# A recommendation tower on one core: a second rows buffer with gathers in the head, and a second parted chunk of layer 1

### What does this kernel compute?

```python
e = jnp.stack([tbl_0[ids[:, 0]], ..., tbl_31[ids[:, 31]]], axis=1)      # 512 x 32 x 32
x0 = prev = e
for W in (filter_0, filter_1):                                          # 1024 x 128, 4096 x 128
    z = jnp.einsum('bhd,bmd->bhmd', x0, prev)
    z = z.reshape(b, h * m, d)
    cur = jax.nn.relu(jnp.einsum('bpd,pn->bnd', z, W[0]))
    prev = cur
    outs.append(cur)
z = jnp.sum(jnp.concatenate(outs, axis=1), axis=-1)                     # 512 x 256
h = jnp.concatenate([z, dense_ctx], axis=1)
h = jnp.maximum(h @ W_top1 + b_top1, 0.0)
h = jnp.maximum(h @ W_top2 + b_top2, 0.0)
y = h @ W_top3
```

### What does the change do?

A second buffer takes the gathered rows of every other batch tile, so that ten gathers of batch tile 1 are issued on GpSimd ahead of the first unit; the first four units then issue four gathers each in place of eight, six, six and six. Chunk 1 is parted like chunk 0: VectorE makes its product in the bank `cur_ps` while that is idle (step 3), ScalarE rounds it to the upper half (step 4), VectorE subtracts for the lower half (step 6), and TensorE contracts it with three f32r matmuls at step 15. The product of chunks 0 and 1 becomes two of half the width. The f32 chunks 2 and 3 move from steps 11 and 13 to steps 12 and 14, and chunk 2, now the first into `cur_ps`, waits for both halves of chunk 1. The halves of the filter are made for two chunks.

```diff
+
+PRODUCTS = [(0, 1), (1, 2), (2, CHUNKS), (LAST, LAST + 1)]
+NPR = len(PRODUCTS)
+PARTED = 2
...
-AT_PRODUCT = [2, 5, 8]
-AT_LAYER1 = {9: 1, 11: 2, 13: 3, 16: 0, 18: LAST}
-AT_PART, AT_PART_F0 = 5, 6
+AT_PRODUCT = [2, 3, 5, 8]
+AT_LAYER1 = {12: 2, 14: 3, 15: 1, 16: 0, 18: LAST}
+AT_UPPER, AT_LOWER, AT_PART_F0 = [6, 4], 6, 6
...
 GATHERS = [(2, 4), (2, 2), (2, 2), (2, 2), (2, 2), (2, 0), (2, 2), (2, 2)]
-GATHERS_FIRST = [(4, 4), (4, 2), (4, 2), (4, 2), (2, 2), (2, 0), (2, 2), (2, 2)]
+
+GATHERS_AHEAD = 10
+GATHERS_FIRST = [(2, 2), (2, 2), (2, 2), (2, 2), (2, 2), (2, 0), (2, 2), (2, 2)]
...
-        rows = sb("rows", [P, FIELDS, COLS])
+        rows_tiles = [sb(f"rows{t}", [P, FIELDS, COLS]) for t in range(2)]
+        rows = rows_tiles[0]
...
-        zq_hi = sb("zq_hi", [P, W], f32r)
-        zq_lo = sb("zq_lo", [P, W], f32r)
-        f0q_hi = sb("f0q_hi", [P, FEATS], f32r)
-        f0q_lo = sb("f0q_lo", [P, FEATS], f32r)
+        zq_hi = [sb(f"zq_hi{c}", [P, W], f32r) for c in range(PARTED)]
+        zq_lo = [sb(f"zq_lo{c}", [P, W], f32r) for c in range(PARTED)]
+        f0q_hi = sb("f0q_hi", [P, PARTED, FEATS], f32r)
+        f0q_lo = sb("f0q_lo", [P, PARTED, FEATS], f32r)
...
                 pool.indirect_dma_start(
-                    out=rows[:, h, :], out_offset=None, in_=tables[h],
+                    out=rows_tiles[t % 2][:, h, :], out_offset=None, in_=tables[h],
...
+            for h in range(GATHERS_AHEAD):
+                gather(h, 1)
...
-                h = 0 if t == 0 else sum(sum(n) for n in GATHERS[EARLY:])
+                h = GATHERS_AHEAD if t == 0 else sum(sum(n) for n in GATHERS[EARLY:])
...
-                                pool.wait_ge(permuted, 2 * to + 2)
+                                pool.wait_ge(permuted, 2 * to + 2 if to > 1 else 3)
...
-                if c == 1 and not first:
+                if c == PARTED and not first:
                     pe.wait_ge(z1_added, unit)
                     pe.wait_ge(lo_done, unit)
                     pe.wait_ge(hi_done, unit)
-                if c == 0 and not first:
+
+                    pe.wait_ge(zq_hi_done[1], unit)
+                    pe.wait_ge(zq_lo_done[1], unit)
+                if c < PARTED and not first:
                     pe.wait_ge(f0q_lo_done, 1)
-                    pe.wait_ge(zq_hi_done, unit)
-                    nc.tensor.matmul(cur_ps[:, :], f0q_hi[:, :], zq_hi[:, :], start=False, stop=False)
-                    nc.tensor.matmul(cur_ps[:, :], f0q_lo[:, :], zq_hi[:, :], start=False, stop=False)
-                    pe.wait_ge(zq_lo_done, unit)
-                    nc.tensor.matmul(cur_ps[:, :], f0q_hi[:, :], zq_lo[:, :], start=False, stop=False)
+                    pe.wait_ge(zq_hi_done[c], unit)
+                    nc.tensor.matmul(cur_ps[:, :], f0q_hi[:, c, :], zq_hi[c][:, :], start=False, stop=False)
+                    nc.tensor.matmul(cur_ps[:, :], f0q_lo[:, c, :], zq_hi[c][:, :], start=False, stop=False)
+                    pe.wait_ge(zq_lo_done[c], unit)
+                    nc.tensor.matmul(cur_ps[:, :], f0q_hi[:, c, :], zq_lo[c][:, :], start=False, stop=False)
                 elif c < LAST:
-                    part = [lo_c <= c < hi_c for lo_c, hi_c in PARTS].index(True)
-                    pe.wait_ge(products, unit * NP + part + 1)
+                    part = [lo_c <= c < hi_c for lo_c, hi_c in PRODUCTS].index(True)
+                    pe.wait_ge(products, unit * NPR + part + 1)
                     nc.tensor.matmul(cur_ps[:, :], f0[:, c, :], z[:, c, :],
-                                     start=(c == (0 if first else 1)), stop=False)
+                                     start=(c == (0 if first else PARTED)), stop=False)
...
-            def upper_part(unit):
-                act.wait_ge(products, unit * NP + 1)
+            def upper_part(unit, c):
+                act.wait_ge(products, unit * NPR + c + 1)
                 act.wait_ge(cur_done, unit)
-                nc.scalar.copy(zq_hi[:, :], z[:, 0, :]).then_inc(zq_hi_done, 1)
+                nc.scalar.copy(zq_hi[c][:, :], z[:, 0, :] if c == 0 else cur_ps[:, :]).then_inc(zq_hi_done[c], 1)
...
             def permute(a, b, t=0):
                 nc.scalar.copy(x_tiles[t % 2][:, a:b, :, :].rearrange("p g j h -> p (g j) h"),
-                               rows[:, :, a * J:b * J].rearrange("p h d -> p d h")).then_inc(permuted, 1)
+                               rows_tiles[t % 2][:, :, a * J:b * J].rearrange("p h d -> p d h")).then_inc(permuted, 1)
...
-                lo_c, hi_c = PARTS[part]
-                dve.wait_ge(b_loaded[part], unit * n)
+                lo_c, hi_c = PRODUCTS[part]
+                load = [a <= lo_c < b for a, b in PARTS].index(True)
+                dve.wait_ge(b_loaded[load], unit * n)
                 dve.wait_ge(a_copied, unit)
-                if lo_c == LAST:
+                if lo_c == 1:
+
+                    dve.wait_ge(z1_added, unit)
+                    nc.vector.tensor_tensor(cur_ps[:, :], a_ps[:, :], b_rows[:, 1, :], ALU.mult).then_inc(products, 1)
+                elif lo_c == LAST:
...
+            def lower_part(unit):
+                dve.wait_ge(zq_hi_done[1], unit)
+                nc.vector.tensor_tensor(zq_lo[1][:, :], cur_ps[:, :], zq_hi[1][:, :].bitcast(f32),
+                                        ALU.subtract).then_inc(zq_lo_done[1], 1)
...
                         if look and q in AT_PRODUCT:
                             product(unit + 1, AT_PRODUCT.index(q))
+                        if look and q == AT_LOWER:
+                            lower_part(unit + 1)
...
                             dve.wait_ge(f0_folded, 2)
-                            nc.vector.tensor_copy(f0q_hi[:, :], f0[:, 0, :]).then_inc(f0q_hi_done, 1)
+                            nc.vector.tensor_copy(f0q_hi[:, :, :], f0[:, 0:PARTED, :]).then_inc(f0q_hi_done, 1)
                         if unit == 0 and q == AT_PART_F0 + 4:
                             dve.wait_ge(f0q_hi_done, 1)
-                            nc.vector.tensor_tensor(f0q_lo[:, :], f0[:, 0, :], f0q_hi[:, :].bitcast(f32),
+                            nc.vector.tensor_tensor(f0q_lo[:, :, :], f0[:, 0:PARTED, :], f0q_hi[:, :, :].bitcast(f32),
```

More of the change, by code:

```diff
@@ L226, in tower @@
         products = sem("products")
-        zq_hi_done = sem("zq_hi_done")
-        zq_lo_done = sem("zq_lo_done")
+        zq_hi_done = [sem(f"zq_hi{c}_done") for c in range(PARTED)]
+        zq_lo_done = [sem(f"zq_lo{c}_done") for c in range(PARTED)]
         f0q_hi_done = sem("f0q_hi_done")
@@ L293, in spread @@
                 here, stored, copied, made, loads_done = [v if first else sp.to_reg(v) for v in (
-                    unit, unit * 32, unit - 1, unit * NP, unit * (16 * REP) - 16 * REP)]
+                    unit, unit * 32, unit - 1, unit * NPR, unit * (16 * REP) - 16 * REP)]
                 if not first:
@@ L355, in _ @@
                 turn(nc.gpsimd.tensor_copy, c).then_inc(turned[1], 1)
+            for h in range(GATHERS_AHEAD):
+                gather(h, 1)
             def lower_part(unit):
-                pool.wait_ge(zq_hi_done, unit)
-                nc.gpsimd.tensor_tensor(zq_lo[:, :], z[:, 0, :], zq_hi[:, :].bitcast(f32),
-                                        ALU.subtract).then_inc(zq_lo_done, 1)
+                pool.wait_ge(zq_hi_done[0], unit)
+                nc.gpsimd.tensor_tensor(zq_lo[0][:, :], z[:, 0, :], zq_hi[0][:, :].bitcast(f32),
+                                        ALU.subtract).then_inc(zq_lo_done[0], 1)
             def add_up(unit, u, pair, tiles=2):
@@ L405, in transpose @@
                 pe.wait_ge(permuted, need)
-                pe.wait_ge(products, unit * NP)
+                pe.wait_ge(products, unit * NPR)
                 pe.wait_ge(hi5_done, unit)
@@ L562, in copy_a @@
                 nc.scalar.copy(a_ps[:, :], a_rows[:, :]).then_inc(a_copied, 1)
-            def upper_part(unit):
-                act.wait_ge(products, unit * NP + 1)
+            def upper_part(unit, c):
+                act.wait_ge(products, unit * NPR + c + 1)
                 act.wait_ge(cur_done, unit)
-                nc.scalar.copy(zq_hi[:, :], z[:, 0, :]).then_inc(zq_hi_done, 1)
+                nc.scalar.copy(zq_hi[c][:, :], z[:, 0, :] if c == 0 else cur_ps[:, :]).then_inc(zq_hi_done[c], 1)
             def hi5(unit):
-                act.wait_ge(products, unit * NP + NP)
+                act.wait_ge(products, unit * NPR + NPR)
                 nc.scalar.copy(zp[:, :], a_ps[:, :]).then_inc(hi5_done, 1)
@@ L653, in body @@
                             evacuate(unit + 2)
-                        if look and q == AT_PART:
-                            upper_part(unit + 1)
+                        if look and q in AT_UPPER:
+                            upper_part(unit + 1, AT_UPPER.index(q))
                         if look and q == AT_HI5:
@@ L710, in first_product @@
                 made = nc.vector.tensor_tensor(dst, y_flat[c], a_first[:, :], ALU.mult)
```

(6 more changed lines are left out.)

### What does the profiler show before the change?

One profiled execution on the slowest core, in us unless ns is written; L12 is line 12 of the kernel. 1 busy time (PEld: TensorE's weight loads), 2 busy tenths in 40 slices (PEclk: granted clock), 3 DMA queues, 4 the chain that ended last, 5 costly groups with the idle time before them and its releaser, 6 DMA issues.

```text
span 883.0 us, 14224 instructions
## 1 busy us (share of the span) xinstructions
PE 856.2 (97%) x3605; PEld 661.2 (75%) x3605; DVE 769.4 (87%) x2348; ACT 677.3 (77%) x2255; POOL 733.6 (83%) x412
## 2 busy tenths in 40 slices
PE   4699999999999999999999999999999999999998
PEld 2477777677777777777777777777777777877784
DVE  7699997798998888899988989998898999888883
ACT  6477887678888777779887777887977778877783
POOL 6338999999998999999798899998887778777873
PEclk9999999999999999999999999999999999999999
DMA  7332333212333222222332222333212222222000
GB/s 195 80 95 71 81 82 80 58 36 71 80 81 81 80 58 47 69 75 80 80 81 68 50 54 75 80 81 81 78 41 52 68 76 78 78 79 67 13 0 1
DMA packets 49199, 61.43 MB, mean 70 GB/s; under 512 B 11589, under 2 KB 23649, under 8 KB 49122
## 3 DMA queue, kind: packets, MB, share of 16 engines
q1 hardware_dynamic: 45410, 58.66, 24.6%
q0 software_dynamic: 3712, 1.91, 1.6%
HBM read 56.46 MB, written 4.07 MB: 69 GB/s over the span
## 4 chain that ended last, share of the span: by engine, by line
PE 92%; POOL 2%; DMA 1%; ACT 1%; SPq 1%; DVE 1%; issue 1%; ACTq 0%
PE y_ps L502 26%; PE y_ps L501 26%; PE y_ps L500 26%; PE cur_ps L426 9%; DMA scaled<-f 1%; POOL scaled L370 1%; SPq L284 1%; PE cur_ps L430 1%; PE cur_ps L422 1%; PE y_ps L543 1%; PE cur_ps L420 1%; PE cur_ps L419 1%; POOL rows L341 1%; DVE z L703 1%; DVE scaled L869 0%
## 5 line engine op out<-in xcount | busy, mean ns | idle before, releaser
L670 ACT ACTIVATE scaled<-y_ps,x 128x128 f32<-128x128 f32 x2048 | 585.9, 378 | 120.1 <-PE y_ps L502 113.7
L869 DVE SCALAR_TENSOR_TENSOR scaled<-y_ps,x,scaled 128x128 f32<-128x128 f32 x2048 | 563.2, 343 | 85.9 <-PE y_ps L502 78.1
L370 POOL TENSOR_TENSOR scaled<-scaled 128x2048 f32<-128x2048 f32 (+2 forms) x192 | 531.3, 2767 | 72.8 <-DVE scaled L869 51.8
L500 PE MATMUL y_ps<-f_hi,cur_hi 128*128 128x512 f32 x1024 | 440.0, 430 | 1.6 <-DVE cur_lo L722 1.6
L502 PE MATMUL y_ps<-f_hi,cur_lo 128*128 128x512 f32 x1024 | 400.6, 391 | 0.0
L501 PE MATMUL y_ps<-f_lo,cur_hi 128*128 128x512 f32 x1024 | 400.3, 391 | 0.0
L500 PEld LDWEIGHTS y_ps<-f_hi,cur_hi 128*128 128x128 f32 x1024 | 192.7, 188 | 64.4 <-DVE scaled L869 15.2
L501 PEld LDWEIGHTS y_ps<-f_lo,cur_hi 128*128 128x128 f32 x1024 | 192.6, 188 | 58.7 <-issue 22.4
L502 PEld LDWEIGHTS y_ps<-f_hi,cur_lo 128*128 128x128 f32 x1024 | 192.5, 188 | 41.1
L341 POOL DMA_INDIRECT rows<-tbl,ids_all x116 | 112.8, 972 | 33.4 <-issue 18.6
L426 PE MATMUL cur_ps<-z,f 128*128 128x512 f32 x194 | 98.7, 592 | 0.0
(11 more groups left out here) (93 smaller groups left out, 291.0 us busy)
## 6 DMA issues: line engine op xcount, KB each, us to landing
b_rows<-xt_dram SPq DMA_DIRECT2D x248, 128.0 KB, 2.6
a_rows<-xt_dram SPq DMA_DIRECT2D x124, 64.0 KB, 1.9
b_rows<-xt_dram SPq DMA_DIRECT2D x124, 64.0 KB
xt_dram<-xt SPq DMA_DIRECT2D x62, 64.0 KB
rows<-tbl,ids_all POOLq DMA_INDIRECT x116
wt_sb<-wt SPq DMA_DIRECT2D x2, 512.0 KB, 4.4
scaled<-tbl SPq DMA_DIRECT2D x8, 112.0 KB
scaled<-tbl SPq DMA_DIRECT2D x4, 140.0 KB
```

The lines of the kernel that those rows point to most:

```text
L370: nc.gpsimd.tensor_tensor(t[:, :, 0:half, :], t[:, :, 0:half, :], t[:, :, n - half:n, :], ALU.add).then_inc(pool_chain, 1)
L500: nc.tensor.matmul(bank, hi, f1_hi[:, cols], start=True, stop=False)
L670: mul = nc.scalar.mul(scaled[:, (u % 2) * J + j, row + r, :], y_ps[step % YB][:, r, :], x_tiles[t % 2][:, u, j, h:h + 1])
L869: nc.vector.scalar_tensor_tensor(a, y_ps[step % YB][:, r, :], x_tiles[t % 2][:, u, j, h:h + 1], a, ALU.mult, ALU.add).then_inc(macs, 1)
```

### How long did it take before?

| | before |
|---|---|
| time, median of 3 runs | 882.57 us (882.43 to 882.78) |
| the profiled execution: its time, its span | 884.83 us, 883.0 us |
| granted TensorE clock, mean | 0.998 |
| TensorE matmul busy | 856.2 us (97%) |
| VectorE busy | 769.4 us (87%) |
| GpSimd busy | 733.6 us (83%) |
| ScalarE busy | 677.3 us (77%) |
| chain that ended last | TensorE 92%, GpSimd 2% |

### Did it help?

The edit hardly moved the run time (-0.26%).

The kernel takes 880.01 us (median of 12 runs, 879.03 to 881.71) against 882.50 us before in the same comparison; the ratio is 0.9974, with a 95% interval of 0.9965 to 0.9983. That is 2.5 us faster, where about 11 us were forecast.

The account below looks back on a forecast made before the run. TensorE, running without a gap, was taken to set the period until another engine delivers late. 882.6 - 5.8 (parted chunk) - 6 (early gathers) + 1 (late banks) = 871.8; predicted 871.5 us, range 868 to 878.

Parts of the forecast that it names:

- The second parted chunk's saving on TensorE: Layer 1: three f32r products replace one more f32 chunk, 0.19 us less in each of 31 units, 5.8 us.
- The early gathers: Ten gathers moved ahead of the loop on GpSimd: 6 us of layer 1's 8.1 us of waiting counted as gained.
- VectorE's subtraction: New subtraction ends near 313.0, TensorE needs the idle bank at step 12 near 313.35: 0.35 us left, called thin.
- The forecast slower case: VectorE 1.0 us later than laid out: TensorE stands 0.65 us in each of 31 units, about 891 us; slower's chance 0.06.
- [B]anks that come free late: TensorE waiting for banks: may give back about 1 us in all, most of it in units with extra reductions.

Follow-up runs that it names:

- one half alone: Only the second rows buffer and the ten early gathers, on the kernel before, layer 1 as before: 876.95 us, ratio 0.9932.
- the other alone: Only the second parted chunk, with one rows buffer and the gathers put back as before: 886.86 us, ratio 1.0044 to the kernel before.

### Why was the prediction wrong?

The change made the kernel 2.5 us faster (882.5 to 880.0 us). About 871.5 us was forecast, with a range of 868 to 878, so the direction was right and the size was not.

- The second parted chunk's saving on TensorE was forecast as 0.19 us in each of 31 units, 5.8 us. Right: a regular unit went from 25.49 to 25.30 us.
- The early gathers were to take away some 6 us of waiting for the low half that GpSimd makes. Right: the two long units of before (1.97 and 3.77 us over the regular) became regular, and with the gathers alone the kernel took 876.95 us, 5.5 less than before. That the size came so near is in part luck. It was a share of 8.1 us in five waits, but these are not five stalls: 4.6 us in three are idle times of the weight loads and 3.5 us in two those of the matmuls behind them, all but 0.2 us of it over the same two stalls.
- VectorE's subtraction was to end 0.35 us ahead of the f32 chunk at step 12 in a regular unit. Right: in one such unit of the trace of after it started at 306.72 and took 0.68 us, and the chunk started at 307.74, 0.34 us after its end. The forecast slower case, a miss of this margin in every unit, did not come.
- "[B]anks that come free late may give back about 1 us in all, most of it in units with extra reductions." This is the step that failed. The mechanism was right, and the term was mis-sized: it measured 8.7 us, in twelve units of 0.55 to 0.90 us. It had not been worked out from rows. The margin was computed for the idle bank at step 12, but a deadline comes earlier: step 11 needs the bank that VectorE empties in step 5. Before, two f32 chunks of 0.87 us stood ahead of step 11 and kept TensorE 1.7 us later there; the change took both away, and left 0.24 us of slack in a regular unit. In four units VectorE first does a reduction of 1.09 us, in seven others other extra work (a second reduction, the rests of the dense input, in unit 0 the lower half of the filter), and TensorE stands at step 11 for what the slack does not cover. The twelfth, unit 22, lost 0.69 us another way: TensorE waited at step 12 for ScalarE, which had waited 0.98 us for gathered rows. The trace of before would have told the size: in a unit with the 1.09 us reduction VectorE was done with step 5 near 287.8, while TensorE, without the chunk that it began at 285.83, would have reached step 11 two steps of 0.68 us later, at 287.2. That is some 0.6 us too late even without the added work, and 0.78 was measured.

The main cause of the lost gain is therefore that no f32 chunk stands at steps 9 and 11 any more, and not the work that parting adds. With the early gathers and only such a move (the three f32 chunks at steps 12, 14 and 15), with no added work on any engine, the kernel took 883.95 us, 7.0 more than with the gathers alone, with stalls in the same twelve units; the change had lost 8.7 in them. And with the whole change, but VectorE's reductions and the rests of the dense input moved to step 17, where VectorE idles, ten of the twelve stalls went and the kernel took 872.33 us, close to the forecast. Open is the 1.9 us by which the twelve units are longer with the parted chunk than with the move alone: no run parts the chunk and keeps f32 chunks ahead of step 11. What makes units 0 and 22 long was read from the trace, and no run took it away.

In sum, from the traces, for 31 units: 5.9 less for the parted chunk, 5.7 less for the gathers, 8.7 more for the twelve units that stall, which makes 2.9 less (796.44 to 793.57 us), beside 2.5 us measured.

### What carries over to other kernels?

Work that stands ahead of a hand-over also gives the engine on the other side time. Before it is shortened or moved, work out for the first bank or buffer behind its old place when it is needed and when it comes free, in the busiest unit and not in a regular one. A change of two parts is best run as two, since here one half alone was faster than the whole, and the other alone slower than the kernel before. Rare extra work on an engine that keeps up only just belongs where that engine idles; "Perfetto Trace Analysis" in the Trainium skill (Optimization Strategy, under Identifying Performance Opportunities) advises to find the gaps on the engine whose time one wants to shorten, and the semaphore and the instruction that end them. In this trace that led from a gap of 0.53 us at step 11 to a reduction a dozen steps earlier.

### What did the runs show of the hardware?

A wait in the records is smaller than what it costs. In unit 9 of after, the records show 0.53 us of idle TensorE before step 11, but the step came 0.78 us later than in a regular unit (1.48 against 0.70). Most of the difference is that a matmul's record is 0.39 us long while matmuls start 0.23 us apart; the rest is that the matmul behind the stalled one started 0.34 us after it, in place of 0.23. Over the kernel the view of waits adds up to 4.1 us in 11 waits for VectorE ahead of step 11, where the distance from step 10 to step 11 grew by 7.0 us in these eleven units. Distances between starts should be summed, not idle times.
